# A mixture-of-experts layer: one-hot products for the token lists, scatter-add into the output, skipped weight rows

## What was changed

The places are turned into lists without DRAM: in eight steps VectorE makes one-hot matrices of the places (column in a row of 128, and row start), and TensorE multiplies them so that for each place its token number and its routing weight come out, before the first unit. The result rows of a routed unit are scaled by the routing weight as they leave PSUM, and an indirect transfer adds them to the rows of the output in DRAM, where the shared result has been stored before; places without a token go to 256 spare rows. Each such transfer waits for that of the unit before. The collecting and adding at the end is gone. The two weight gathers of a unit become one. The units are walked in two interleaved halves (even positions walk the first half, odd ones the second), so that a unit often has the expert of the unit two before, whose weights lie in its buffer; then the gather's indices for partitions 16 to 127 lie beyond the bound and those rows are skipped. Token gathers are issued four units ahead instead of three.

```diff
...
-    YW = 4
-    PLACED = 19
+    HT = NT // 2
+    HOTS = TOPK * NT // HT
...
+        hot = sb("place_hot", [P, 2, HT, P])
+        hot_row = sb("row_hot", [P, 2, HT, 2, LR])
...
+                for par in range(2):
+                    sp.dma_start(raw[:, par, :], a["moe_w"][0]).then_inc(sw_got[par], 16)
...
-                sp.wait_ge(scattered, 16 * NT * TOPK)
-                sp.dma_start(list_i[:, :], listed.rearrange("(r p) o -> r (p o)", p=P)).then_inc(list_loaded, 16)
...
+                for t in range(NT):
+                    sp.wait_ge(added, t + 1)
+                    sp.dma_start(out_rows[t], acc[:, t, :]).then_inc(out_stored, 16)
...
+                def fetch_x(g):
+                    pool.wait_ge(x_at_set, g.u + 1).then_inc(pool_passed, 1)
...
+                def fetch_w(g):
+                    pool.wait_ge(w_at_set, g.u + 1).then_inc(pool_passed, 1)
                     pool.wait_ge(w1_lo, g.split - 1).then_inc(pool_passed, 1)
-                    gather_w(raw1, w1_rows, g.par, w1_got)
                     pool.wait_ge(w2_lo, g.split - 1).then_inc(pool_passed, 1)
-                    gather_w(raw2, w2_rows, g.par, w2_got)
+                    pool.indirect_dma_start(raw[:, g.par, :], None, expert_w,
+                                            bass.IndirectOffsetOnAxis(w_at[:, g.par, :], 0),
+                                            bounds_check=(NE + 1) * P - 1, oob_is_err=False)\
+                        .then_inc(w_got[g.par], 16)
                 pool.memset(ones[:, :], 1.0).then_inc(const_set, 1)
...
-                pool.wait_ge(rt, PLACED)
-                for t in range(NT):
-                    for k in range(TOPK):
-                        pool.indirect_dma_start(listed, bass.IndirectOffsetOnAxis(placei[:, k, t:t + 1], 0),
-                                                ids[:, t, k:k + 1], None).then_inc(scattered, 16)
                 def slot(g):
+                    if (g + 4).exists:
+                        fetch_x(g + 4)
                     if (g + 3).exists:
-                        fetch(g + 3)
+                        fetch_w(g + 3)
                     pool.wait_ge(y_at_set, g.u + 1).then_inc(pool_passed, 1)
+                    if g.first(SU + 1):
+                        pool.wait_ge(out_stored, 16 * NT)
+                    else:
+                        pool.wait_ge(y_stored[1 - g.par], 16 * UR * (g.turn + g.par)).then_inc(pool_passed, 1)
                     for h in range(UR):
                         pool.wait_ge(y_made, UR * g.u + (h + 1)).then_inc(pool_passed, 1)
-                        pool.indirect_dma_start(yr, bass.IndirectOffsetOnAxis(y_at[:, g.par, h:h + 1], 0),
-                                                y[:, g.par, h, :], None).then_inc(y_stored[g.par], 16)
+                        pool.indirect_dma_start(out, bass.IndirectOffsetOnAxis(y_at[:, g.par, h:h + 1], 0),
+                                                y[:, g.par, h, :], None, compute_op=ALU.add)\
+                            .then_inc(y_stored[g.par], 16)
                 for n in range(3):
-                    fetch(Unit(0, SU + n))
+                    fetch_x(Unit(0, SU + n))
+                    fetch_w(Unit(0, SU + n))
+                fetch_x(Unit(0, SU + 3))
...
-                        act.activation(y[:, g.par, h, :], dps[:, h, :], ACT.Copy).then_inc(y_made, 1)
+                        act.activation(y[:, g.par, h, :], dps[:, h, :], ACT.Copy,
+                                       scale=list_f[:, 2, bass.ds(UR * g.u + h, 1)]).then_inc(y_made, 1)
...
-                def turned_list():
-                    dve.wait_ge(list_loaded, 16)
+                def hots(q):
+                    par, k, t = q % 2, q * HT // NT, slice(q * HT % NT, q * HT % NT + HT)
+                    if q > 1:
+                        dve.wait_ge(list_up, q - 1)
+                    def each(v, n):
+                        return bcast(v.rearrange("p (t o) -> p t o", o=1), [P, HT, n])
+                    def across(v, n):
+                        return bcast(v.rearrange("p (o c) -> p o c", o=1), [P, HT, n])
+                    ids, ws = hot_row[:, par, :, 0, :], hot_row[:, par, :, 1, :]
+                    dve.tensor_tensor(ws, each(row_start[:, k, t], LR), across(row_starts, LR), ALU.is_equal)\
+                       .then_inc(hot_made, 1)
+                    dve.tensor_tensor(hot[:, par, :, :], each(column[:, k, t], P), across(columns, P), ALU.is_equal)\
+                       .then_inc(hot_made, 1)
+                    dve.wait_ge(hot_made, 4 * q + 1)
+                    dve.tensor_tensor(ids, ws, each(token_no[:, t], LR), ALU.mult).then_inc(hot_made, 1)
+                    dve.wait_ge(hot_made, 4 * q + 3)
+                    dve.tensor_tensor(ws, ws, each(wk[:, k, t], LR), ALU.mult).then_inc(hot_made, 1)
+                def lists():
+                    tokens, rows, ws = (list_f[:, n, :] for n in range(3))
+                    number = xps[:, 0, 0:LR]
+                    dve.wait_ge(list_up, HOTS)
+                    dve.scalar_tensor_tensor(out=rows, in0=number, scalar=0.0, in1=unused,
+                                             op0=ALU.is_equal, op1=ALU.mult).then_inc(list_made, 1)
+                    dve.tensor_scalar(ws, xps[:, 0, LR:2 * LR], 1.0, None, ALU.mult).then_inc(list_made, 1)
+                    dve.wait_ge(list_made, 1)
+                    dve.scalar_tensor_tensor(out=tokens, in0=number, scalar=-1.0, in1=rows,
+                                             op0=ALU.add, op1=ALU.add).then_inc(list_made, 1)
+                    dve.wait_ge(list_made, 3)
+                    dve.tensor_scalar(rows, tokens, 1.0, None, ALU.mult).then_inc(list_made, 1)
+                    dve.tensor_scalar(list_i[:, :], tokens, 1.0, None, ALU.mult).then_inc(list_made, 1)
+                    dve.wait_ge(list_made, 5)
...
+                    dve.wait_ge(list_made, 6)
+                    dve.tensor_scalar(tokens, token_i[:, :], 1.0, None, ALU.mult).then_inc(list_made, 1)
+                    dve.wait_ge(list_made, 7)
...
+                            step(lambda: dve.tensor_scalar(column_i[:, :, :], placei[:, :, :], P - 1, None,
+                                                           ALU.bitwise_and))
+                            step(lambda: dve.tensor_scalar(column[:, :, :], column_i[:, :, :], 1.0, None, ALU.mult))
+                            step(lambda: dve.tensor_tensor(row_start[:, :, :], place[:, :, :], column[:, :, :],
+                                                           ALU.subtract))
...
+                    step(lambda: dve.tensor_tensor(kept[:, :], unit_e[:, 2:RU], unit_e[:, 0:RU - 2], ALU.is_equal))
+                    step(lambda: dve.scalar_tensor_tensor(out=w_rows[:, 2:RU], in0=kept[:, :], scalar=beyond,
+                                                          in1=w_rows[:, 2:RU], op0=ALU.mult, op1=ALU.add))
...
-                    if (g + 2).exists and not g.lists:
+                    if (g + 2).exists:
                         x_rest(g + 2)
+                        if (g + 4).exists and not (g + 4).first(SU + 2):
+                            set_x_at(g + 4)
                         if (g + 2).splits:
                             w1_rest(g + 2)
                     if (g + 4).exists and not (g + 4).first(SU + 3):
-                        set_at(g + 4)
+                        set_w_at(g + 4)
...
-                def total(i, n, first=False):
-                    t = YW * i + n
-                    row = acc[:, bass.ds(t, 1), :].rearrange("p a d -> p (a d)")
-                    dve.wait_ge(y_got[n], 16 * (i + 1))
-                    for k in range(TOPK):
-                        if not (first and n == 0 and k == 0):
-                            dve.wait_ge(summed, TOPK * t + k)
-                        dve.scalar_tensor_tensor(out=row, in0=yg[:, n, k, :], scalar=wk[:, k, bass.ds(t, 1)],
-                                                 in1=row, op0=ALU.mult, op1=ALU.add).then_inc(summed, 1)
+                    if g.known and g.c == SU - 2:
+                        set_w_at(g + 4)
...
+                for q in range(HOTS):
+                    hots(q)
+                lists()
+                for n in range(2):
+                    set_w_at(Unit(0, SU + n))
+                    set_x_at(Unit(0, SU + n))
+                set_y_at(Unit(0, SU))
...
-                dve.wait_ge(added, UR * SU)
-                for n in range(YW):
-                    total(0, n, first=True)
...
+                for q in range(HOTS):
+                    pe.wait_ge(hot_made, 4 * q + 4)
+                    for t in range(HT):
+                        last = pe.matmul(xps[:, 0, 0:2 * LR], hot[:, q % 2, t, :],
+                                         hot_row[:, q % 2, t, :, :],
+                                         start=(q == 0 and t == 0), stop=(q == HOTS - 1 and t == HT - 1))
+                    last.then_inc(list_up, 1)
+                pe.wait_ge(list_made, 4)
...
```

(92 more changed lines are left out.)

54 lines of the change are left out of this document (6 added, 48 removed).

## What the kernel has to compute

```python
def _L0_ffn_ref(hidden_states, gate_w, expert_bias, w_gate, w_up, w_down, sw_gate, sw_up, sw_down):
    x = hidden_states.reshape(-1, H)
    scores = jax.nn.sigmoid(x.astype(jnp.float32) @ gate_w.T)
    _, topk_idx = lax.top_k(scores + expert_bias[None, :], TOP_K)
    topk_w = jnp.take_along_axis(scores, topk_idx, axis=-1)
    topk_w = topk_w / jnp.sum(topk_w, axis=-1, keepdims=True)
    combine = jnp.zeros((T, E), dtype=x.dtype).at[jnp.arange(T)[:, None], topk_idx].set(topk_w)

    def step(acc, ws):
        wg, wu, wd, cw = ws
        return (acc + cw[:, None] * _swiglu_ffn(x, wg, wu, wd), None)
    routed, _ = lax.scan(step, jnp.zeros_like(x), (w_gate, w_up, w_down, combine.T))
    shared = _swiglu_ffn(x, sw_gate, sw_up, sw_down)
    return (routed + shared).reshape(orig_shape)
# x = x + _L0_ffn_ref(_layernorm(x), ...)
```

## Baseline

| what | value |
| --- | --- |
| time, median of three runs (lowest to highest) | 1575.8 us (1566.77 to 1581.09) |
| time of the profiled execution | 1574.42 us |
| span of the profiled execution | 1572.6 us |
| TensorE (PE) busy | 1331.6 us, 85% |
| VectorE (DVE) busy | 964.6 us, 61% |
| ScalarE (ACT) busy | 636.2 us, 40% |
| GpSimd (POOL) busy | 728.1 us, 46% |
| moved by DMA | 210.80 MB, mean 134 GB/s |
| granted TensorE clock, mean | 0.918 |

### One profiled run, no edit

How to read it: one execution, slowest core, us unless ns; L and a number is a source line. 1 busy time by engine, 2 the same in 40 slices (tenths; PEclk the granted TensorE clock), 3 DMA queues, 4 the chain that set the end, 5 groups by cost and what they waited for, 6 DMA issues and landing times. The chain is left out here.

```text
span 1572.6 us, 22983 instructions
## 1 busy us (share of the span) xinstructions
PE 1331.6 (85%) x8114; PEld 1152.6 (73%) x8114; DVE 964.6 (61%) x1432; ACT 636.2 (40%) x990; POOL 728.1 (46%) x590
## 2 busy tenths in 40 slices
PE   5999999996599999999993347979999999999920
PEld 4888888886478778788882237869888899989920
DVE  5454544442257488889888773356566666666657
ACT  4222222112355346554541122236566666656610
POOL 1323333320445354444431037647677777777610
PEclk9999999998699999999995558979999999999965
DMA  5000000000223233233321055266777777777778
GB/s 217 15 14 13 13 13 13 0 0 1 65 91 107 94 113 125 89 130 108 125 76 40 14 150 41 20 215 228 262 268 269 261 272 267 267 267 267 254 275 298
DMA packets 64184, 210.80 MB, mean 134 GB/s; under 512 B 10038, under 2 KB 10610, under 8 KB 57220
## 3 DMA queue, kind: packets, MB, share of 16 engines
q0 software_dynamic: 30656, 123.31, 22.7%
q1 hardware_dynamic: 33476, 86.80, 17.5%
HBM read 176.97 MB, written 33.11 MB: 134 GB/s over the span
## 5 line engine op out<-in xcount | busy, mean ns | idle before, releaser
L1986 PE MATMUL m_g_ps<-m_xT_halves_sb,m_w_halves_sb 128*128 128x256 f32 x2640 | 336.2, 287 | 10.1 <-issue 9.3
L1986 PEld LDWEIGHTS m_g_ps<-m_xT_halves_sb,m_w_halves_sb 128*128 128x128 f32 x2640 | 325.6, 194 | 11.8 <-issue 11.7
L1366 PE MATMUL k_g_ps<-cols_halves,k_w_halves_sb 128*128 128x512 f32 x768 | 184.7, 397 | 5.3 <-DVE k_hidden_halves_sb L1253 3.9
L1378 PE MATMUL k_d_ps<-k_w_halves_sb,k_hidden_halves_sb 128*128 128x512 f32 x768 | 185.7, 395 | 0.0
L1366 PEld LDWEIGHTS k_g_ps<-cols_halves,k_w_halves_sb 128*128 128x128 f32 x768 | 145.7, 191 | 37.0 <-issue 5.0
L1378 PEld LDWEIGHTS k_d_ps<-k_w_halves_sb,k_hidden_halves_sb 128*128 128x128 f32 x768 | 142.9, 189 | 31.4 <-issue 2.9
L2002 PE MATMUL m_d_ps<-m_w_halves_sb,m_hidden_halves_sb 128*128 128x512 f32 x660 | 164.0, 398 | 0.0
L1782 DVE TENSOR_TENSOR m_w_halves_sb<-m_w_raw_sb,m_w_halves_sb 128x2048 fp32r<-128x2048 f32 x49 | 112.4, 2293 | 80.5 <-ACT m_w_halves_sb L1715 80.5
L1666 POOL DMA_INDIRECT m_w_raw_sb<-moe_w,m_w_at_sb x94 | 138.9, 1477 | 31.4 <-issue 30.5
L530 PE MATMUL proj_ps<-attn_w_halves_sb,hT_halves_sb 128*128 128x512 f32 x576 | 143.9, 404 | 1.6 <-DVE hT_halves_sb L370 1.6
L1700 POOL DMA_INDIRECT expert_rows<-m_y_rows_sb,m_y_at_sb x94 | 111.2, 1183 | 64.3 <-ACT m_y_rows_sb L1751 44.1
(11 more groups left out here) (223 smaller groups left out, 2237.9 us busy)
## 6 DMA issues: line engine op xcount, KB each, us to landing
k_w_raw_sb<-ffn_w SPq DMA_DIRECT2D x64, 512.0 KB, 3.4
m_y_of_tile_sb<-expert_rows SPq DMA_DIRECT2D x16, 1024.0 KB, 7.6
xin_sb<-x SPq DMA_DIRECT2D x8, 512.0 KB, 3.4
k_x_sb<-x SPq DMA_DIRECT2D x8, 512.0 KB, 4.2
k_vT_sb<-ctx SPq DMA_DIRECT2D x8, 512.0 KB, 3.6
xn_rows<-k_xn_rows_of_batch_sb SPq DMA_DIRECT2D x8, 512.0 KB, 3.0
m_x_rows_sb<-xn_rows SPq DMA_DIRECT2D x8, 512.0 KB, 8.1
out<-acc SPq DMA_DIRECT2D x16, 256.0 KB, 7.0
```

What stands on the lines that cost most here:

```text
L1366: last = pe.matmul(gps[:, c, :], w1(par, x, k, c), cols[:, y, k, bass.ds(j * TB, TB)], start=(m == 0 and k == 0), stop=(m == 2 and k == KC ...
L1378: last = pe.matmul(dps[:, t, :], hh[:, par, x, c, t * P:(t + 1) * P], w2(par, y, c), start=(e == 0 and m == 0 and c == 0), stop=(e == FS - ...
L1986: last = pe.matmul(gps[:, g.par, part, c, :], w1h[:, g.par, i, w:w + P], xh[:, g.par, j, k, :], start=(m == 0 and k == 0), stop=(m == 2 an ...
```

## On the chip

Run time went up by 0.72%.

The changed kernel takes 1585.67 us (median of 8 runs) against 1578.59 for the kernel before in the same comparison: ratio 1.0072, 95% interval 1.0047 to 1.0096. It is slower by 0.7%. The profiled span went from 1572.6 to 1581.0 us.

The account below looks back on a forecast made before the run. TensorE was taken as the limit of the routed stage (busy 97.08 us of 100), with the gains at its edges: 1575.8 - 62 - 20 - 9 + 40 - 3 gives about 1522. Predicted 1523 us, range 1502 to 1556.

Parts of the forecast that it names:

- The end: Behind the last product: of about 69 us of collecting and adding, 7 stay for evictions and last scatter-add, 62 go.
- The list: Between the first layers ending at 1020.2 and starting at 1042.7: without the trip through DRAM about 20 us go.
- the idle time beside the small scatters: Between 960 and 980, TensorE idle for 8.8 us while the 64 small scatters run: 9 us taken off.
- The one-hots in front of the first unit: Eight groups before the first unit, 29 us on VectorE; with last products, list steps and a turn, 40 us added.
- The routed stage: TensorE is the limit, busy 97.08 us of 100; fewer bytes and transfers win only idle time, 3 us.
- additions in DRAM too slow for a slot: Routed units: scatter-adds taking 12 us against a 9.8 us slot lose over 100 us, about 1625; slower by over 1% 0.08.

## Looking back

### Why the prediction was wrong

The forecast was 1523 us, 3% faster; the kernel became 0.7% slower (1585.67 against 1578.59 us). Point by point, in the profiled runs:

- The end. The collecting and adding behind the last product was to lose 62 us. It lost 53.1 (68.8 to 15.7): right, but 9 us short, because the scatter-adds of the last units go one after the other. In the trace the last unit's first addition begins after 5.06 us idle, and the chain of waits leads to it from the addition before (issued at 1566.13, landed 4.92 us later); with plain stores the same stretch takes 7.8 us.
- The list. The forecast took off 20 us for its trip through DRAM and 9 for the idle time beside the small scatters; the stretch of the shared units lost 31.9 us. Right in sum; the two terms were not measured apart.
- The one-hots in front of the first unit were to cost 40 us and cost 39.0. Right.
- The routed stage. It was to win 3 us, since TensorE is the limit there at 97% busy. It lost 54.3 (461.1 to 515.4 us). This is the step that failed, and it alone turned the sign.

What the step missed is a second limit close beside TensorE's. Weights are fetched in a ring: a landing lets ScalarE split them, the split comes before the results in ScalarE's order, the results release GpSimd's result transfers, and behind these GpSimd issues the token gathers and then the weight gather of the unit two later. In the kernel before, the weight halves were ready 1.7 us (median) before the first layer that uses them, and TensorE waited 0.0 us for them in the whole stage; its few idle microseconds, 8.9, were waits for token rows, and these did go. By that slack, the ring could grow by about 1.7 us a turn unseen (an estimate). The page's chain of waits pointed there, with GpSimd on top and the weight gather as its first line:

```profile
POOL 17%; issue 13%; DVE 4%; DMA 4%; PE 2%; POOLq 1%; ACT 0%; DVEq 0%; ACTq 0%
POOL m_w_raw_sb L1666 7%; POOL listed_tokens L1690 4%; DVE acc L1939 3%; POOL m_x_rows_sb L1674 3%; POOL expert_rows L1700 3%; DMA m_w_raw_sb<-moe_w,m_w_at_sb 2%; PE m_g_ps L1986 2%; DMA m_x_rows_sb<-xn_rows,m_x_at_sb 1%; DMA listed_tokens<-m_choice_ids_sb,m_places_int_sb 1%; PE m_d_ps L2002 0%; DMA m_y_of_tile_sb<-expert_rows 0%; DMA m_list_int_sb<-listed_tokens 0%; PE m_x_ps L1971 0%; DVE m_hidden_sb L1803 0%; ACT m_y_rows_sb L1751 0%
```

The prediction counted GpSimd's transfers and left out their order.

The change made the ring longer in both halves. From a split to the weight gather two units later it takes 15.2 us instead of 12.5. Three things stand in the way there, and the runs do not price them one by one: two additions take GpSimd 1.6 us each where the stores took 1.0 to 1.4; the token gather of the unit four ahead needs indices that VectorE sets only after the turn of the same slot; and the token gathers, not the weight gather as before, now often meet VectorE's 2.29 us split (28 of the last 88 started during one, 4 before). From the gather to its split, a full gather takes 8.6 us instead of 6.8, with all 12 KB of each row in one transfer, and one of 16 partitions 5.7. Two units thus take 20.9 or 23.8 us. TensorE waited 50.2 us of the stage for weight halves, and its first layers took 295.9 us instead of 283.4, as the granted clock is lower behind such a wait (in one layer behind 5.17 us idle it was 0.80, and the layer took 7.32 us instead of 6.00).

The main cause, then, is that the weight gather leaves too late: it stands last in GpSimd's order, as it did before, but now behind longer work. With only the order of the two gathers swapped the kernel took 1539.77 us, ratio 0.9729 (0.9689 to 0.977), the routed stage 464.1 us against 461.1 before, and the waits for weight halves fell to 10.8 us. The additions, the joined gather and the skipping were all still there.

Storing instead of adding left the stage at 521.5 us, since GpSimd then waited for the token indices (30.9 us between 1110 and 1490). Token gathers three units ahead left it at 522.6, but there TensorE waited 50.5 us for token rows and none for weights, so that run does not price the wait for indices. Both together gave 486.6, still with 27.3 us of waits for token rows. The late landing of full gathers adds to the late start: with every unit skipping the stage took 486.0 us (one run), 29 less. But the swap won 51 with the full gathers kept, so the two do not add up as parts of a sum.

The way in which the prediction feared to end slower, additions in DRAM too slow for a slot, was not it: with the additions kept and the order swapped the stage has nearly its old length. Nor was it the joining: with two gathers again the stage took 521.1 us. The swapped kernel's 0.9729 is near the forecast's own ratio (1523 / 1575.8 = 0.966). Its routed stage is still not shorter than that of the kernel before, though it fetches less: full gathers are split 9.1 us (median) after their issue there, and TensorE still waits the 10.8 us for weight halves. Whether that is all was not tested.

### What to carry to other kernels

A stage with its main engine 97% busy can still have a ring of nearly equal length beside it; before taking another engine's slack as free, follow the ring (landing, split, results, transfers, next gather) and read how long before its use each input is ready: here 1.7 us. On an engine that issues in order, put the transfer that is needed first in front, and no transfer ahead of it that waits for something of the same slot. If shortening one way moves nothing, look first at what the main engine waits for now: it may have become something else, as the token rows did here.

### What the hardware showed that was not expected

- A GpSimd gather that starts during VectorE's two-input split is held until its end. In the changed kernel the token gather at 1219.80 took 2.45 us, ending 0.89 us behind the split (1219.07 + 2.29 = 1221.36); the undisturbed ones near it take 0.98 to 1.02 us. Of 38 gathers that started during such a split 36 ended 0.8 to 0.9 us behind it, after 1.9 to 3.1 us; two that started within 0.02 us of its start were not held. This puts 1 to 2 us onto whichever transfer comes then, the weight gather in the swapped kernel (2.92 us). The Trainium skill (SBUF — State Buffer, section "Who interferes with whom") says that a VectorE instruction with two SBUF inputs contends with a GpSimd instruction that reads SBUF, and the trace agrees. The Trainium skill also says, in the same section, that such an instruction was not seen to stall transfers issued by GpSimd; for these indirect ones, which read their indices from SBUF, the trace differs, and the measurement decides.
- Adding costs more than storing, both in issue (1.6 against 1.0 to 1.5 us for 128 rows of 2 KB) and on the queues. The page's row of GpSimd's queue of the changed kernel (packets, MB, share of 16 engines):

```profile
q0 software_dynamic: 27824, 80.57, 22.6%
```

  and of the kernel with plain stores:

```profile
q0 software_dynamic: 21808, 80.57, 15.5%
```

  The bytes are the same; 6,016 packets more are 64 for each of the 94 additions.
- Skipping 112 of 128 partitions leaves GpSimd's time as it was (1.01 us) and takes only some 3 us of 8.6 off the time from the issue to the split. Why 16 rows take so long was not tried.
